# Weight conversions on one engine and tile dependencies in place of a barrier, in an attention and spiking-FFN layer on eight cores

**Profiler page.** How to read it: one execution, slowest core, us unless ns; L and a number is a source line. 1 busy time by engine, 2 the same in 40 slices (tenths; PEclk the granted TensorE clock), 3 DMA queues, 4 the chain that set the end, 5 groups by cost and what they waited for, 6 DMA issues and landing times.

```text
span 1669.4 us, 26770 instructions; the slowest of 8 cores (1652.9 to 1669.4 us)
## 1 busy us (share of the span) xinstructions
PE 1347.1 (81%) x8997; PEld 838.4 (50%) x8997; DVE 722.5 (43%) x1257; ACT 384.5 (23%) x836; POOL 137.6 (8%) x252
## 2 busy tenths in 40 slices
PE   1254699999999999999999999999990462549895
PEld 0132466666666666666666666666660131214442
DVE  3221244546546465464554645546343122225553
ACT  2233221322313223132131221322221112021121
POOL 1344300000000000000000000000002031120100
PEclk9976799999999999999999999999995655769998
DMA  6767601101011011110111101110018565247785
GB/s 180 241 207 244 199 27 62 49 31 58 33 64 58 20 58 34 63 58 22 63 45 45 58 33 51 46 45 32 20 43 276 183 195 177 71 154 243 239 263 185
DMA packets 66560, 174.20 MB, mean 104 GB/s; under 512 B 9671, under 2 KB 10071, under 8 KB 66410
## 3 DMA queue, kind: packets, MB, share of 16 engines
q1 hardware_dynamic: 34234, 77.90, 16.6%
q0 software_dynamic: 16128, 54.60, 9.3%
q10 hardware_dynamic: 16064, 39.98, 6.3%
HBM read 121.99 MB, written 50.46 MB: 103 GB/s over the span
## 4 chain that ended last, share of the span: by engine, by line
PE 70%; DMA 15%; DVE 6%; ACT 3%; issue 3%; POOL 1%; ACTq 1%; SPq 1%; DVEq 0%; POOLq 0%
PE PS L517 26%; PE PS L496 25%; PE PS L401 7%; PE PS L908 4%; DMA AM<-cnt_scratch 3%; DMA XF<-WfcT 2%; DMA XF<-WprojT 2%; PE PS L679 2%; DMA OB<-WkT 2%; PE PS L405 2%; PE PS L809 1%; DVE OB L934 1%; ACT YS L526 1%; DMA OB<-Wk 1%; PE PS L417 1%
## 5 line engine op out<-in xcount | busy, mean ns | idle before, releaser
L496 PE MATMUL PS<-SCA,AB 128*128 128x256 bf16 x4096 | 540.5, 276 | 47.9 <-ACT RB L501 47.9
L517 PE MATMUL PS<-AB,AM 128*128 128x512 bf16 x2048 | 541.6, 385 | 6.3 <-ACT YS L526 4.6
L496 PEld LDWEIGHTS PS<-SCA,AB 128*128 128x128 bf16 x4096 | 403.7, 99 | 211.4 <-issue 58.4
L505 DVE TENSOR_TENSOR AM<-RB 128x256 bf16<-128x256 f32 x512 | 220.2, 430 | 561.3 <-PE PS L517 261.9
L501 ACT ACTIVATE RB<-PS 128x256 f32<-128x256 f32 x512 | 196.1, 383 | 762.4 <-PE PS L496 314.8
L517 PEld LDWEIGHTS PS<-AB,AM 128*128 128x128 bf16 x2048 | 189.0, 99 | 164.8 <-issue 25.6
L401 PE MATMUL PS<-SCA,AM 128*128 128x256 bf16 x1024 | 138.0, 278 | 47.6 <-DVE SCA L409 32.8
L551 DVE SCALAR_TENSOR_TENSOR AM<-YS,AM 128x1024 bf16<-128x1024 f32 x128 | 156.0, 1219 | 0.8
L401 PEld LDWEIGHTS PS<-SCA,AM 128*128 128x128 bf16 x1024 | 101.1, 99 | 63.9 <-issue 50.7
L908 PE MATMUL PS<-AM,AB 128*128 128x512 bf16 x384 | 91.6, 387 | 39.0 <-issue 28.1
L272 POOL DMA_DIRECT2D OB<-WkT x11 | 5.9, 537 | 1076.8 <-ACT AB L276 1074.6
(11 more groups left out here) (123 smaller groups left out, 755.2 us busy)
## 6 DMA issues: line engine op xcount, KB each, us to landing
XF<-x SPq DMA_DIRECT2D x64, 512.0 KB, 4.6
out<-OB POOLq DMA_DIRECT2D x32, 512.0 KB, 6.6
xn_scratch<-SCA ACTq DMA_DIRECT2D x16, 512.0 KB, 2.7
xtm_scratch<-SCA ACTq DMA_DIRECT2D x32, 256.0 KB, 3.2
mq_scratch<-SCA ACTq DMA_DIRECT2D x16, 512.0 KB, 2.7
cnt_scratch<-AM ACTq DMA_DIRECT2D x32, 256.0 KB, 2.2
AB<-xtm_scratch SPq DMA_DIRECT2D x32, 256.0 KB, 9.7
AM<-cnt_scratch SPq DMA_DIRECT2D x32, 256.0 KB, 5.8
```

Of the source, the lines that this page charges most:

```text
L496: pl.comp("tensor", lambda te, hb=hb, lt=lt, rh=rh, c=c: te.matmul(hb[:, 0:256], lt, rh, start=(c == 0), stop=(c == 7)), reads=a1keys(c * ...
L505: pl.comp("vector", lambda v, h2=h2, rr=rr: v.tensor_mul(h2, rr, rr), reads=[krr], writes=[("h2", g3)])
L517: pl.comp("tensor", lambda te, yb=yb, lt=lt, rh=rh, j=j: te.matmul(yb[:], lt, rh, start=(j == 0), stop=(j == 31)), reads=[kh2] + a2keys(j ...
```

**Timings so far.**

| what | value |
|---|---|
| median of 3 runs | 1675.16 us (1670.76 to 1846.56) |
| the profiled execution's own time | 1671.0 us |
| its span, slowest core (all cores 1652.9 to 1669.4) | 1669.4 us |
| TensorE busy | 1347.1 us, 81% of the span |
| VectorE, ScalarE, GpSimd busy | 722.5, 384.5, 137.6 us |
| chain of waits: TensorE, DMA, VectorE | 70%, 15%, 6% |
| granted TensorE clock, mean of the cores | 0.917 to 0.92 |

**Computes.**

```python
xn = layernorm(x)
# attention part s (16 heads of 64)
mixed_q = xn @ Wq + bq;  mixed_k = xn @ Wk + bk
q_w = softmax((mixed_q @ Wqa + bqa) * scale, over tokens)
pooled_q = sum_s q_w[s, h] * mixed_q[s, h, :]
mixed_qk = mixed_k * pooled_q
k_w = softmax((mixed_qk @ Wka + bka) * scale, over tokens)
pooled_k = sum_s k_w[s, h] * mixed_qk[s, h, :]
s = (pooled_k * mixed_q) @ Wt + bt + mixed_q
# FFN part
y = relu(xn @ W_fc.T) ** 2 @ W_proj.T
g = silu(five spiking steps on y, mean of the spikes)
out = x + s * g
```

**Modification.**

1. From WkT on, all conversions in the staging path run on GpSimd.
2. The conversion of Wk moves ahead of the scores of k, and goes to `AB2[:, 0:8192]`, where WkT lay (last read at L768).
3. With blocks 8 to 11 of `AB2` free of Wk, mixed_q of blocks 0 to 11 is loaded after the scores of k; before, it was 0 to 7 there and 8 to 15 after pooling. Blocks 12 to 15 are still loaded after `pool_phase("k")` in program order, to the buffer of the scores.
4. The barrier of all engines ahead of the last stage is gone; the keys `x0`, `spk`, `h2` and `ys` are named in its place by the loads of x and of the counts, and by the silu.

```diff
-            ceng = ("vector", "scalar")[ppc[0] % 2] if cast_ceng[0] else \
-                   ("scalar", "gpsimd")[ppc[0] % 2]
+            ceng = ("vector", "scalar")[ppc[0] % 2] if cast_ceng[0] is True else \
+                   ("scalar", "gpsimd")[ppc[0] % 2] if cast_ceng[0] is False else \
+                   "gpsimd"
...
+        cast_ceng[0] = "gp"
         cast_nslots[0] = 2
         for d in range(8):
             cast(WkT_d[d * 128:(d + 1) * 128, :], AB2[:, d * 1024:(d + 1) * 1024],
...
-                   writes=[("xf3", t % 2)])
+                   writes=[("xf3", t % 2), ("x0", t % 2)])
...
+            alias = [("spk",)] if t % 2 == 0 else [("spk",), ("h2", 2), ("h2", 3)]
...
-                   reads=[("cntd", t)], writes=[("cntr", t % 2)])
+                   reads=[("cntd", t)], writes=[("cntr", t % 2)] + alias)
...
+        for d in range(8):
+            cast(Wk_d[d * 128:(d + 1) * 128, :],
+                 AB2[:, d * 1024:(d + 1) * 1024], a2keys(d * 1024, 1024))
+        cast_flush()
         p0_xnload(12, extra=[("SC1",)])
         p0_xnload(13, extra=[("SC1",)])
         for b in range(NB):
...
-        for bb in range(8):
+        for bb in range(12):
...
-        for d in range(8):
-            cast(Wk_d[d * 128:(d + 1) * 128, :],
-                 AB2[:, 24576 + d * 1024: 24576 + (d + 1) * 1024],
-                 a2keys(24576 + d * 1024, 1024))
-        cast_flush()
-
         softmax_en(SC2, [("SC2k", b) for b in range(NB)], SC1,
                    [("SC1e",), ("SC1",), ("xnb", 0), ("xnb", 1)])
-        pool_phase("k", AB2, 24576, a2keys(24576, 8192))
+        pool_phase("k", AB2, 0, a2keys(0, 8192))
...
-        for bb in range(8, NB):
...
+        for bb in range(12, NB):
...
-        pl.barrier()
...
-                reads=[("cntr", t % 2)], writes=[("g3", t % 2), galias])
+                reads=[("cntr", t % 2)],
+                writes=[("g3", t % 2), galias, ("ys", t % 2)])
```

More of the change, by code:

```diff
@@ L823, in build_nc @@
                    reads=[("mqd", bb)], writes=a2keys(base, 2048))
[L824 to L827, removed]
+        for cl in range(3):
+            pl.patch_total([("A2", 16 + 4 * bb + o) for bb in range(4 * cl, 4 * cl + 4)
+                            for o in range(4)], "gpsimd", f"lm{cl}")
         for t in range(2):
@@ L857, in build_nc @@
                         15: [("xtb", 1)] + [("SC2k", b_) for b_ in range(8, 16)]}
-        for bb in range(8, NB):
[L859 to L865, removed]
+        for bb in range(12, NB):
+            dst = SCA[:, (bb - 12) * 2048:(bb - 11) * 2048]
+            pl.dma("gpsimd", "lm3",
                    lambda g, bb=bb, dst=dst: g.dma_start(dst, mq_d[bb]),
-                   reads=[("mqd", bb)], writes=wkeys)
-        pl.patch_total([("A2", 16 + 4 * bb + o) for bb in range(8, 12)
-                        for o in range(4)], "gpsimd", "lm2")
+                   reads=[("mqd", bb)], writes=MQ_SLOT_KEYS[bb])
         pl.patch_total([k for bb in range(12, NB) for k in MQ_SLOT_KEYS[bb]],
```

**Forecast.** TensorE was taken to bound the first stage, a serial chain the middle, and latency of count loads the output. Savings of 34 + 12 + 23 less 9 give 60 us, from 1671 to 1611 us, range 1594 to 1634.

**Effect.** Run time went down by 2.6%.

The changed kernel takes 1628.5 us (median of 8 runs, 1624.5 to 1631.6), the kernel before 1672.0 us beside it. The ratio is 0.9736, with a 95% interval of 0.9720 to 0.9752: about 44 us less.

What follows compares the result with a forecast made beforehand.

Steps and rivals of the forecast that it cites:

- WkT under the FFN: Middle stage, before the exponential of q: WkT conversions on GpSimd alone run inside the last FFN block, about 34 us less.
- The exponential of k: Middle stage: it could start at 1401.1 but starts at 1413.4, behind conversions of Wk; 12 us less.
- The late Wt: Between pooled_k and the first output matmul: Wt loaded and converted beside the pooling over k, some 23 us less.
- The burst of mixed_q loads: At the scores of k: mixed_q loads meet xn blocks 14 and 15, so the scores end some 9 us later.
- The output stage keeps its length: Last stage: bound by the latency of its loads of counts, so its length does not change.
- The strongest way to end slower: GpSimd's work beside FFN and chain at half pace or less, FFN delayed, three waits kept: about 1720 us; slower 0.01.

**Why the prediction was right or wrong.**

The direction and the range were right (1611 us forecast, 1594 to 1634 as the range, 1628.5 us measured), the size was too large: 60 us forecast, 44 measured. Stretches below are means of the eight cores in the profiled executions; there the whole difference is 39 us, since the first stage was 3.5 us longer after.

**Main cause, as forecast.** The middle stage is a serial chain, and three of its stretches waited for weight conversions: 27.4 us went at the exponential of q, 11.7 at the exponential of k and 28.2 ahead of the first output matmul. Of these 67 us, 20 came back where loads now collide and 4 in the output stage, which leaves 43. With only the conversions from WkT on moved to GpSimd the kernel took 1645 us, 27 us less; with everything but that move 1648 us, 24 us less. Both free the exponential of k, and the first alone still loses 2.4 us at the late Wt, so together they give 42 us and not 51.

**WkT under the FFN: 34 us forecast, 27 found.** From the FFN's last evictions to the exponential of q it is 25.5 us, down from 52.9. The mechanism was right and the size off for two reasons. I had read the slowest core alone, where the stretch was 56.4 us, 3.5 above the mean of the cores. And I had ScalarE issue the twelve xn loads from 1262.5 us on and take the exponential near 1271, which leaves the issue 8 us, about what it took before (6.0 to 7.7 us over the cores); in heavier traffic it took 10.5 to 12.6 us.

**The step that was missing: what the earlier loads collide with, 11 us.** I counted the earlier xn loads as free. They now run beside the 8.4 MB of xtm, the copy of xn that the pooling reads, whose loads took up to 27.7 us to land in place of 16.8, and the pooling over q waited for them: 7.8 us at its start and some 3 us more up to the first scores. With the xn loads issued behind xtm on the same queue the largest landing was 12.0 us, the waits were gone, and the kernel took 1608.6 us; some 7 us of that gain is ScalarE's, which no longer issued the loads ahead of the exponential.

**The exponential of k: 12 us forecast, 11.7 found.** It now follows its maximum in 4.9 us (the reduction itself) and not in 16.6. Either half of the change gives this alone.

**The late Wt: 23 us forecast, 28.2 found.** The first output matmul comes 1.1 us behind pooled_k, down from 29.3. I had expected GpSimd alone to end the conversion a few us late; it was ready. Only 6 us of it are the barrier: with the barrier alone put back 7.4 us stood there, and the kernel took 1633.2 us. The other 22 are the loads and conversions of Wt, which had been held in GpSimd's queue behind mixed_q loads that waited for Wk's last reader, the matmuls of L700. The slowest core before, from 1445 us on:

```profile
1450.92 2.09 POOL L866 DMA_DIRECT2D AB<-mq_scratch  x4 [36.66 <-PE PS L700]
```

Neither the change nor the prediction asks whether these conversions are needed, and they are done twice. Both kernels convert Wt to `AM[:, 0:8192]` right after the pooling over q (L742 before, L744 after) and again after the pooling over k (L873 before, L866 after), and no instruction in between writes these columns; the traces hold 32 loads of Wt, and it has 16 pieces. By this reading the 22 us need not be hidden at all: without the second conversion they would not arise. No run leaves it out, so this is not shown.

**The burst of mixed_q loads: 9 us lost forecast, 9.4 lost.** The scores of k took 51.1 us in place of 41.7. With the burst held back until the last xn blocks had landed they took 42.4 us, and the kernel 1618.5 us. That the size fits is partly luck: the forecast had one load of 13.6 us in place of 4.3, and the trace has two, of 8.6 and 8.2 us in place of 3.8 and 3.7. Both count, because the four loads of blocks 12 to 15 name one common key (`SC1`), so that block 15 is not asked for until block 14 has landed.

**"The output stage keeps its length": wrong, 4.3 us lost.** It grew from 182.7 to 187.0 us. The keys that replaced the barrier made every load of counts name the same old buffer, so each waited for the one before to land: the gap in SyncE's queue went from 0.09 to 1.01 us per tile. With the key on the first two loads only, the stage took 182.8 us, and the kernel 1622.7 us; over all kernels run, the stage took 187.0 to 188.4 us with the key on every load and 182.7 to 183.2 without. I had read that list of keys as a guard for the start and not as a chain through all 32 tiles.

**Not part of it.** The first stage ended 3.5 us later in the profiled run after. The last FFN block, the only one that the change touches, took 53.6 us on the cores of both kernels, and in the six experiments the stage ended between 1248.4 and 1250.5 us, so this is spread between executions.

The strongest way to end slower did not come about. VectorE did slow down beside GpSimd, but the FFN had room for it.

Left open: how much of the heavier traffic comes from the other seven cores doing the same at the same time. No run separates them.

**What to carry to other kernels.**

When a stretch of a serial chain waits for conversions, put them on the engine whose queue holds nothing of the chain and let them start at the release of their buffer; and ask at once what the freed engine will issue earlier, and beside which loads. Put the loads that the chain needs next first on one queue; bursts that are needed late wait for them. When keys or semaphores take the place of a barrier, check that they bind only the first use: a key that a loop names in each turn is a chain through the loop. And before you hide a load or a conversion, look whether its result already lies where it is wanted: here the Wt that was waited for had been there since soon after the pooling over q, though no run shows what leaving the second copy out gives.

**What the runs showed of the hardware that I had not expected.**

VectorE slowed down beside GpSimd's conversions. Between 1200 and 1235 us its squaring in the FFN, a product with both inputs in SBUF, has these rows; the kernel before and then the kernel after, core 0 of both (busy us and mean ns behind the bar):

```profile
L505 DVE TENSOR_TENSOR AM<-RB 128x256 bf16<-128x256 f32 x20 | 8.5, 425 | 16.6 <-PE PS L517 13.1 <-PE PS L496 3.3
```

```profile
L506 DVE TENSOR_TENSOR AM<-RB 128x256 bf16<-128x256 f32 x20 | 13.6, 678 | 12.9 <-PE PS L518 10.1 <-PE PS L497 2.8
```

The mean rose from 425 to 678 ns, and single ones took up to 1283 ns, which is 425 ns and more than the 0.62 us of one conversion. It cost nothing, since VectorE was idle between them and the last block kept its 53.6 us. The Trainium skill, "SBUF — State Buffer", section "Who interferes with whom", says that a VectorE instruction with two SBUF inputs contends with a GpSimd instruction that reads SBUF; the trace agrees.

The issue of DMAs takes longer in heavier traffic: the same twelve loads held ScalarE's queue for 7.6 us before and for 11.5 us after on the slowest core (6.0 to 7.7 and 10.5 to 12.6 over the cores), and SyncE's for 12.4 to 14.3 us where they were issued behind xtm. An engine that computes should not issue a burst into a busy stretch.
